# A routed layer between two attention layers: its halves and its values move between the engines' programs

## What was changed

On every engine the steps of tile 0 are issued ahead of those of tile 1 between the narrow layers and the wide slots. VectorE does tile 0's gate and output sums first, then all four key parts of tile 1; the masking ("shifted") comes after the first wide maximum, the sums and values of tile 1 go into slot 0, and every later step of tile 1 up to "normed" one slot later than it was. Two steps that tile 0 has left (moments and normalisation of its elements 4 to 7) go into slots 1 and 2. Tile 1's values use other PSUM banks (3, 4, 2, 3), among them the bank of the wide outputs and those of the wide transposed probabilities. For elements 0, 1 and 2 the wide keys are written to SBUF by ScalarE in four instructions per unit, where VectorE did it in one. The `keep_busy` products in this stretch go from 47 to 18. GpSimd's scaling of x for tile 0 waits for tile 0's "x1n".

```diff
@@ -1139,11 +1139,12 @@
 
     def __init__(self, nc, ctx, ps_all, sb, X):
         self.nc, self.sb, self.X, self.ps_all = nc, sb, X, ps_all
-        self.ev, self.nth = [], None
+        self.ev, self.order = [], []
         for tile in range(NT):
-            ev, self.nth = counted(
+            products = ("k0 k1 k2 k3 v0 v1 v2 v3", "k0 k1 v0 v1 k2 k3 v2 v3")[tile]
+            ev, nth = counted(
                 nc, ctx, f"tile{tile}",
-                tensor="gathered_act gathered_dve dense_mask k0 k1 k2 k3 v0 v1 v2 v3 attended_t projected x1n_t "
+                tensor=f"gathered_act gathered_dve dense_mask {products} attended_t projected x1n_t "
                        "hidden ff scattered0 scattered1",
                 scalar="u_ready tokens_sb selT_ready exps attended_sb x1n_sb hidden_sb0 hidden_sb1 tanhs0 tanhs1 "
                        "normed_act",
@@ -1154,6 +1155,7 @@
                        "v_late v_fours v_twos v_sum attended x1 squares2 square_sum2 mean_square2 x1n cubed0 cubed1 "
                        "inner0 inner1 gated0 gated1 x2 spread_x2 y0 stats0 var0 y1 shift stats1 var1 normed_dve")
             self.ev.append(ev)
+            self.order.append(nth)
         self.once, self.nth_once = counted(nc, ctx, "once", tensor="biases", scalar="biases_spread biases_sb",
                                            pool="d_bias later_biases key_mask")
         big, spare = sb["big"][:], sb["VW"][:].rearrange("p r w -> p (r w)")
...
@@ -1168,6 +1170,12 @@
     PARTS = [slice(j, min(j + 4, KC)) for j in range(0, KC, 4)]
     HALVES = slice(0, FF // 2), slice(FF // 2, FF)
 
+    def product_bank(self, tile, step, part):
+
+
+        at = (3, 4, 2, 3)[part] if tile == 1 and step == "values" else (0 if tile else 5) + part % 2
+        return self.ps_all[:, at, :]
+
     def rows(self, tile):
         return slice(tile * 128, (tile + 1) * 128)
...
@@ -1207,13 +1215,16 @@
             for part in parts:
                 if step == "keys" and part >= 2:
                     pe.wait_ge(ev[f"k{part - 2}_prod"], nth[f"k{part - 2}_prod"])
-                if step == "values" and part < 2:
+                if step == "values" and part == 0 and tile == 1:
+                    pe.wait_ge(self.once["biases_sb"], self.nth_once["biases_sb"])
+                if step == "values" and part < 2 and tile == 0:
                     pe.wait_ge(ev[f"k{part + 2}_prod"], nth[f"k{part + 2}_prod"])
-                if step == "values" and part >= 2:
-                    pe.wait_ge(ev[f"v{part - 2}_prod"], nth[f"v{part - 2}_prod"])
+                if step == "values" and part >= 2 and (tile == 0 or part == 3):
+                    before = 0 if tile == 1 else part - 2
+                    pe.wait_ge(ev[f"v{before}_prod"], nth[f"v{before}_prod"])
                 js = self.PARTS[part]
                 for j in range(js.start, js.stop):
-                    last = nc.tensor.matmul((a, b)[part % 2][:, (j - js.start) * D:(j - js.start + 1) * D],
+                    last = nc.tensor.matmul(self.product_bank(tile, step, part)[:, (j - js.start) * D:(j - js.start + 1) * D],
                                             self.repeat[:, j, :], source, start=True, stop=True)
                 last.then_inc(ev[f"{step[0]}{part}"], 1)
         if step == "attended":
...
@@ -1259,16 +1270,24 @@
 
         if b % 4 == 0:
             done = "normed_act" if b % NB < 4 else "normed_dve"
-            eng.wait_ge(self.ev[b // NB][done], self.nth[done])
+            eng.wait_ge(self.ev[b // NB][done], self.order[b // NB][done])
+
+    def keys_read(self, pe):
+
+        pe.wait_ge(self.ev[1]["k3_prod"], self.order[1]["k3_prod"])
+
+    def values_read(self, pe):
+
+        pe.wait_ge(self.ev[1]["v3_prod"], self.order[1]["v3_prod"])
 
     def late_bank_free(self, pe, slot):
 
-        if slot in (0, 1, 4, 5, 6):
-            done = {0: "x1", 1: "hidden_sb1", 4: "x2", 5: "y0", 6: "y1"}[slot]
-            pe.wait_ge(self.ev[1][done], self.nth[done])
+        if slot in (1, 2, 4, 5, 6):
+            done = {1: "x1", 2: "hidden_sb1", 4: "x2", 5: "y0", 6: "y1"}[slot]
+            pe.wait_ge(self.ev[1][done], self.order[1][done])
 
     def scalar(self, act, tile, step):
-        nc, sb, ev, nth, rows = self.nc, self.sb, self.ev[tile], self.nth, self.rows(tile)
+        nc, sb, ev, nth, rows = self.nc, self.sb, self.ev[tile], self.order[tile], self.rows(tile)
...
@@ -1520,6 +1541,7 @@
             last.then_inc(ev["normed_dve"], 1)
 
 
+KEYS_BY_SCALAR = (0, 1, 2)
...
@@ -1561,18 +1583,16 @@
         free = PT_ps[:, 0, :]
         keep_busy(nc, sb, free, 6)
         layer.tensor(pe, 0, "normed")
+        layer.tensor(pe, 0, "hidden")
         layer.tensor(pe, 1, "gather")
-        layer.tensor(pe, 0, "hidden")
         layer.tensor(pe, 1, "mask")
-        keep_busy(nc, sb, free, 12)
+        keep_busy(nc, sb, free, 2)
+        layer.tensor(pe, 0, "second")
+        keep_busy(nc, sb, free, 6)
+        layer.tensor(pe, 0, "scatter", 0, 1)
         layer.tensor(pe, 1, "keys", 0, 1)
+        layer.tensor(pe, 1, "values", 0, 1)
         keep_busy(nc, sb, free, 4)
-        layer.tensor(pe, 0, "second")
-        layer.tensor(pe, 1, "keys", 2)
-        keep_busy(nc, sb, free, 4)
-        layer.tensor(pe, 0, "scatter", 0, 1)
-        layer.tensor(pe, 1, "keys", 3)
-        keep_busy(nc, sb, free, 9)
 
         def scores(b, u, p):
             pe.wait_ge(q_ready, 2 * b + u + 1)
@@ -1626,16 +1646,16 @@
             b, n, r, z = i + LEAD, i + 1, i - 1, i - LAG
             if has(i):
                 scores(i, 1, p)
-            if i == -1:
-                layer.tensor(pe, 1, "values", 0, 1)
             if has(n):
                 pe.wait_ge(xt_ready, n + 1)
                 if i >= B - 4:
                     pe.wait_ge(follow["freed"]["turned"], i - (B - 4) + 1)
                 project(sb["d_q"], n, q, 0, bank_a, q_done)
-            if i == 0:
+            if i == -1:
+                layer.tensor(pe, 1, "keys", 2)
+            if i == 1:
                 layer.tensor(pe, 1, "projected")
-            if i == 1:
+            if i == 2:
                 layer.tensor(pe, 1, "hidden")
             if has(z):
                 pe.wait_ge(v_ready, 2 * r + 1)
@@ -1647,18 +1667,24 @@
                 if i >= B - 3:
                     pe.wait_ge(follow["freed"]["projected"], i - (B - 3) + 1)
                 project(sb["d_k"], n, q, 0, bank_c, k_done)
+                if i == -1:
+                    layer.tensor(pe, 1, "keys", 3)
             if has(r):
                 transpose_probs(r, 1)
             if has(n):
                 after(pe, y_ready, i - 1)
+                if i == 0:
+                    layer.tensor(pe, 1, "values", 3)
                 project(sb["d_q"], n, q, 1, bank_b, q_done)
+                pe.wait_ge(q_ready, 2 * n + 1)
                 if i == -1:
-                    layer.tensor(pe, 1, "values", 2, 3)
-                pe.wait_ge(q_ready, 2 * n + 1)
+                    layer.keys_read(pe)
+                    scores(n, 0, q)
+                    layer.tensor(pe, 1, "values", 2)
                 project(sb["d_k"], n, q, 1, bank_a, k_done)
             if has(r):
                 values(r, 0, q)
-            if has(n):
+            if has(n) and i != -1:
                 scores(n, 0, q)
             if has(i):
                 if has(n):
@@ -1674,6 +1700,8 @@
                     pe.wait_ge(follow["freed"]["projected"], 3)
                 nc.tensor.matmul(bank_c[:], sb["xT"][:, p, :], sb["d_v"][:, 512:1024], start=True, stop=True)\
                     .then_inc(v_done, 1)
+            if i == 0:
+                layer.values_read(pe)
             if has(i):
                 transpose_probs(i, 0)
             if has(b):
@@ -1685,13 +1713,11 @@
                 nc.tensor.transpose(bank_a[:, 0:S], X[:, b, :], sb["ident"][:]).then_inc(xt_done, 1)
             if has(r):
                 values(r, 1, q)
-            if i == -1:
-                keep_busy(nc, sb, PT_ps[:, 0, :], 5)
-                layer.tensor(pe, 1, "attended")
-                keep_busy(nc, sb, PT_ps[:, 0, :], 7)
-            if i in (0, 3, 4, 5):
+            if i in (0, 1, 3, 4, 5):
                 pe.wait_ge(v_ready, 2 * i + 2)
             if i == 0:
+                layer.tensor(pe, 1, "attended")
+            if i == 1:
                 layer.tensor(pe, 1, "normed")
             if i == 3:
                 layer.tensor(pe, 1, "second")
@@ -1763,6 +1789,15 @@
                                             bias=sb["d_qbs"][:, pair:pair + 1], scale=sb["d_qs"][:, pair:pair + 1])
             last.then_inc(q_ready, 1)
 
+        def keys_out(n, q, c):
+            act.wait_ge(k_done, 2 * n + c + 1)
+            after(act, s_done, 2 * (n - 2) + c + 1)
+            for e in range(HP):
+                pair = HP * c + e
+                last = nc.scalar.activation(keys[:, q, pair, :], (bank_c, bank_a)[c][:, e * S:(e + 1) * S], ACT.Identity,
```

(65 more changed lines are left out.)

## What the kernel has to compute

```python
def L0_ffn(x, ...):                      # 16 heads of 8, CAP = 0.125 of the positions
    weights = (x @ router_w)[..., 0] + router_b[0]
    topv, topi = jax.lax.top_k(weights, k)            # k = 16 of 128
    sel_idx = jnp.sort(topi[:, :kc], axis=1)          # kc = 15 tokens of each batch element
    x_sel = x[bidx, sel_idx]
    hn = rmsnorm(x_sel, ln1)
    q, kk, v = rope(heads(hn @ wq), pos_sel), rope(heads(hn @ wk), pos_sel), heads(hn @ wv)
    a = softmax(einsum('bhqd,bhkd->bhqk', q, kk) / sqrt(hd) + m_sel[:, None])
    o = einsum('bhqk,bhkd->bhqd', a, v).transpose(0, 2, 1, 3).reshape(b, kc, d) @ wo
    x1 = x_sel + o
    x2 = x1 + gelu(rmsnorm(x1, ln2) @ w1) @ w2
    return zeros_like(x).at[bidx, sel_idx].set(x2 * w_sel[..., None]) + x * (1.0 - sel_mask)[..., None]

def L1_attn(x, ...):                     # 16 heads of 64
    Q, K, V = ((x @ W.T + b).reshape(B, N, 16, 64) for W, b in ((Wq, bq), (Wk, bk), (Wv, bv)))
    w = softmax(einsum('bnhd,bmhd->bhnm', Q, K) * (SCALE * adaptive_scale)[None, :, None, None])
    y = x + (einsum('bhnm,bmhd->bnhd', w, V).reshape(B, N, 1024) @ Wo.T + bo)
    return (y - mean(y)) / sqrt(var(y) + EPS) * gamma + beta

x = _layernorm(x + L0_ffn(x, ...))
x = _layernorm(x + L1_attn(x, ...))
```

## The kernel as it stood

| | |
|---|---|
| time, median of 3 runs | 665.03 us (662.85 to 665.21) |
| profiled execution: its time / span of the core | 663.18 us / 661.4 us |
| TensorE matmul busy / weight load busy | 565.1 us (85%) / 452.6 us (68%) |
| VectorE busy | 511.2 us (77%) |
| ScalarE busy | 385.6 us (58%) |
| GpSimd busy | 294.3 us (44%) |
| first and last start of the maxima of the wide scores (L1860, x32) | 278.6 and 507.2 us |

### One profiled run, no edit

The page is one execution under the profiler, slowest core; times in us unless marked ns, Lnnn a source line. Parts: engine busy times, 40 slices in busy tenths (PEclk is TensorE's granted clock), DMA queues, the critical chain, the costliest instruction groups (busy, mean ns, idle before and its releaser), DMA issues. The chain is left out here.

```text
span 661.4 us, 19240 instructions
## 1 busy us (share of the span) xinstructions
PE 565.1 (85%) x7498; PEld 452.6 (68%) x7504; DVE 511.2 (77%) x1206; ACT 385.6 (58%) x818; POOL 294.3 (44%) x501
## 2 busy tenths in 40 slices
PE   4588989999998779779999999999998768998860
PEld 3366777677666665658888887888886657777750
DVE  8568888778986788866888888767767587888547
ACT  2578766566653411356656676666776357867543
POOL 2225566565432330124444555464556445443325
PEclk9689999999998999889999999999999799999995
DMA  5545843222210000000000000000001123111002
GB/s 146 168 144 166 226 133 99 58 76 65 57 43 2 1 1 1 1 1 1 1 1 1 2 1 1 1 2 1 1 1 49 49 58 93 54 50 43 2 1 64
DMA packets 43097, 30.91 MB, mean 47 GB/s; under 512 B 2816, under 2 KB 41728, under 8 KB 42368
## 3 DMA queue, kind: packets, MB, share of 16 engines
q1 hardware_dynamic: 42576, 29.39, 15.4%
q10 hardware_dynamic: 432, 0.29, 0.3%
HBM read 9.49 MB, written 1.05 MB: 16 GB/s over the span
## 5 line engine op out<-in xcount | busy, mean ns | idle before, releaser
L913 DVE TENSOR_REDUCE mx<-banks 128x8 f32<-128x1024 f32 x96 | 117.1, 1220 | 42.9 <-PE banks L461 42.8
L1991 POOL TENSOR_TENSOR P<-P,rinv 128x1024 f32<-128x1024 f32 x32 | 60.8, 1901 | 72.1 <-DVE rinv L1872 72.1
L1611 PE MATMUL banks<-xT,loaded_last 128*128 128x128 f32 x512 | 66.8, 279 | 1.9 <-ACT VW L1291 0.8
L1611 PEld LDWEIGHTS banks<-xT,loaded_last 128*128 128x128 f32 x512 | 61.2, 193 | 4.3 <-issue 2.0
L746 ACT ACTIVATE P<-banks 128x1024 f32<-128x1024 f32 x48 | 49.4, 1030 | 24.0 <-PE banks L479 24.0
L746 ACT ACTIVATE PT<-banks 128x1024 f32<-128x1024 f32 x48 | 49.3, 1027 | 23.5 <-PE banks L479 23.2
L1051 POOL TENSOR_TENSOR ve<-mv,eps 128x1 f32<-128x1 f32 x48 | 9.1, 189 | 116.7 <-DVE mv L966 116.7
L1761 ACT ACTIVATE QW<-banks,d_qbs,d_qs 128x128 f32<-128x128 f32 x128 | 48.1, 460 | 17.2 <-PE banks L1611 17.2
L479 PE MATMUL banks<-big,minus 64*128 64x128 bf16 x768 | 55.0, 220 | 0.0
L1753 ACT ACTIVATE PT<-banks 128x1024 f32<-128x1024 f32 x32 | 32.8, 1024 | 34.9 <-PE banks L1592 34.9
L1868 DVE TENSOR_REDUCE rsum<-P 128x8 f32<-128x1024 f32 x32 | 39.0, 1218 | 16.9 <-ACT P L1748 16.7
(11 more groups left out here) (348 smaller groups left out, 1620.4 us busy)
## 6 DMA issues: line engine op xcount, KB each, us to landing
KW<-big SPq DMA_DIRECT2D x102, 128.0 KB, 2.4
VW<-big SPq DMA_DIRECT2D x42, 128.0 KB, 2.4
loaded_last<-in_last_dram SPq DMA_DIRECT2D x2, 768.0 KB, 4.8
loaded_late<-in_late_dram SPq DMA_DIRECT2D x1, 1026.0 KB, 5.5
loaded_late<-in_late_dram SPq DMA_DIRECT2D x1, 1025.5 KB, 5.7
ctx<-in_ctxT_dram SPq DMA_DIRECT2D x1, 1024.0 KB, 5.2
QW<-in_repeat_dram SPq DMA_DIRECT2D x1, 1024.0 KB, 5.6
kmask<-in_mask_BxS_ik_dram SPq DMA_DIRECT2D x1, 1024.0 KB, 5.2
```

Of the source, the lines that this page charges most:

```text
L913: nc.vector.tensor_reduce(sb["mx16"][:, :, 4 * g:4 * g + 4], S_ps.rearrange("p j (e k) -> p j e k", k=S), op=ALU.max, axis=AX.X).then_inc( ...
L1611: last = nc.tensor.matmul(bank[:, e * S:(e + 1) * S], weight[:, pair * 128:(pair + 1) * 128], sb["xT"][:, q, :], start=True, stop=True)
L1991: nc.gpsimd.tensor_tensor(sb["P"][:, u, :, :], sb["P"][:, u, :, :], bc(sb["rinv"][:, u, :], 2, S), ALU.mult).then_inc(p_ready, 1)
```

## Timing with the edit

Faster: a run takes 0.64% less time than it did.

| | before | changed |
|---|---|---|
| time, median of 9 runs each | 665.45 us (662.85 to 668.27) | 660.54 us (657.42 to 665.50) |
| ratio, with its 95% interval | | 0.9936 (0.9908 to 0.9964) |
| profiled execution: its time / span | 663.18 / 661.4 us | 657.71 / 655.9 us |

The account below looks back on a forecast made before the run. The prediction took one chain through VectorE's program, from tile 0's norm to the first wide maximum, as the bound; 9 us gained minus 2.5 us lost in slots 0 and 1 gave 6.5 us less, 658.5 us, range 654.5 to 663.0.

Parts of the forecast that it names:

- The start of the slots 9 us earlier: Between narrow layers and wide slots: VectorE's first wide maximum starts at about 269.5 us instead of 278.55, 9 us earlier.
- statistics 3.5 us earlier: Before the wide slots: tile 0's statistics are ready for ScalarE at 261 us instead of 264.6, about 3.5 us earlier.
- a chain of 8.5 us in place of 14: From tile 0's statistics through normalisation, transposition, projections and scores to the first wide maximum: 8.5 us instead of 14.
- 1.5 us more in slot 0: Slot 0, already full on VectorE, loses the key write but gets values and their sums: 1.5 us added.
- 1 us more in slot 1: Slot 1 waits for TensorE and ScalarE, and ScalarE gets about 3 us more of keys: 1 us added.
- The later slots keep their length: Slots after slot 1 were claimed to stay as long as before, adding nothing to the time.
- The sum: Over the changed stretch: 9 us gained minus 2.5 us given back, 6.5 us less, for 658.5 us.
- The clock, counted within the range: TensorE, with 18 unread products instead of 47, may idle longer and drop clock more often; no separate size given.
- The way to the other side: Values in slot 0 hold PSUM banks, slots 0 to 2 each grow about 4 us, time 668 us; slower given 0.07.

## Looking back

### Why the time fell by 4 us, and where the prediction was right and wrong

The main cause of the outcome: the wide slots start earlier. With the halves' steps reordered and the keys on ScalarE, VectorE's first maximum of the wide scores comes 23.49 us after tile 0's normed tokens in place of 33.05, and by slot 1 the changed kernel is 9.9 us ahead (a slot is counted from VectorE's first row sums in it). The new order alone, with the keys left on VectorE, brings that maximum to 27.16 us, the keys on ScalarE alone to 31.98 us. Then 5.8 us are lost again, 4.9 of them in slots 2 and 3, because tile 1's gate on VectorE stands ahead of a wide maximum that TensorE waits for. With the gate behind that maximum, and nothing else moved, the ratio to the kernel before was 0.9878 (0.9819 to 0.9936), where the changed kernel has 0.9936 (0.9908 to 0.9964), and slots 2 and 3 took 29.58 us in place of 34.57. That run has only 4 executions, and its interval touches the other one. With the keys left on VectorE the same move of the gate took the ratio from 1.0026 (1.0003 to 1.0050) to 0.9963 (0.9940 to 0.9985), and there the intervals lie apart.

- **The start of the slots 9 us earlier: right.** It was put together from statistics 3.5 us earlier (3.83 measured) and a chain of 8.5 us in place of 14 from there to the first maximum (8.24 in place of 13.97). The normed tokens took 0.29 us in place of 1.91 once GpSimd's scaling waited for them, as predicted. The Trainium skill, "Advanced Engine Details and Errata", section "VectorE Performance Modes", says that VectorE's second SBUF port is shared with GpSimd, and that GpSimd's instructions and those of VectorE that use both ports hinder each other; this case's trace agrees, since the step took 1.91 us where it ran beside a GpSimd operation of 1.90 us, and 0.29 us where it ran ahead of that operation. Not foreseen was that 1.2 us are lost again at once: the first row sums come 4.79 us after the first maximum in place of 3.60, behind ScalarE's write of the second unit's keys, and 3.59 us with the keys back on VectorE.
- **1.5 us more in slot 0: wrong sign.** Slot 0 became 1.52 us shorter, 13.83 in place of 15.35 us. The prediction counted VectorE's work in the slot, which was busy for 12.53 of 14.40 us, as if that were its length. The kernel before with the keys on ScalarE alone has a slot 0 of 13.12 us, and the changed kernel with the keys back on VectorE has 15.34: it is the key write on VectorE, which stands between the maxima and holds back the next scores, that makes this slot long. The larger part of the difference, by these traces, is TensorE's clock about that wait: with the keys on VectorE TensorE waits 2.44 and 1.97 us, and slot 0 has a granted clock of 0.89 in both kernels, where it has 1.00 with the keys on ScalarE. In the kernel before three groups of products behind the wait took 4.95 us in place of 3.19.
- **1 us more in slot 1: right in size by luck,** 0.91 us in the profiled executions. The reason given was ScalarE's added keys. With the keys back on VectorE slot 1 was no shorter, 15.37 us at a clock of 1.00, and the kernel before with the keys on ScalarE alone has 0.42 us more in it. In the changed kernel the granted clock of this slot was 0.89, after TensorE had waited 1.93 us ahead of the second unit's scores, and two other executions with the same wait took 16.5 us.
- **"The later slots keep their length": the step that failed.** They do from slot 4 on. Slot 2 took 2.23 us more and slot 3 2.65 us more. The diff showed that the gate moves from the head of slot 2 to a place ahead of the next maximum, and the prediction did not price it. It costs twice. Ahead of the maximum its 3 us are on the chain, which is 2.3 us of slot 2; GpSimd runs beside it, so that its first two instructions take 2.41 us, as they did at the head of the slot in the kernel before, and behind the maximum all four take 1.5 us. And TensorE waits 3.08 us, after which its clock was 0.50 in the window from 322 to 326 us, the lower of its two levels (1.2 and 2.4 GHz). With 11 unread products in that wait slot 3 took 14.33 us at full clock in place of 16.98, in one trace; the median of that kernel was 660.61 us, no lower. The Trainium skill, "TensorE: Matmul & The Clock Gate", section "What's actually happening", says that only these two levels occur and that idleness brings the lower one; the rows agree, as scores of 1.16 us took 2.08 us.
- **The sum.** Predicted 9 - 1.5 - 1 = 6.5 us less. Measured in the traces 9.9 us by slot 1, then -0.9, -2.2 and -2.7: 4.1 us less. The time, 660.54 us, lies within the range of 654.5 to 663.0 in part by luck: slot 0, priced 3 us too high, made up for most of the 4.9 us of two slots that were not priced.
- **The clock, counted within the range:** the granted clock was no lower where unread products were taken away; between the statistics and the first maximum it was 1.00 with them at 18 and 0.88 with them at 47. It was lower in slots 1, 2 and 3, 0.89, 0.96 and 0.84 in place of 1.00, and 1.00 in slots 2 and 3 once the gate stood behind the maximum.
- **The way to the other side,** slots 0 to 2 longer by 4 us each, did not happen: slot 0 was shorter, slot 1 0.9 us and slot 2 2.2 us longer.

Whether the two parts of the change gain more together than apart is not shown. The keys on ScalarE alone gave 0.9965 (0.9938 to 0.9993), the new order alone, with the gate behind, 0.9963 (0.9940 to 0.9985), both with the gate behind 0.9878. The point values multiply to 0.9928; the interval of the third is too wide to call the difference shown by the times. In the traces moving the keys brings the first maximum forward by 3.67 us in the new order, where the keys on VectorE make it wait 3.33 us for the second unit's product, and by 1.07 us in the old order, where a wait of 2.5 us for value products stands ahead of it either way. From the normed tokens to the row sums of slot 4 the keys on ScalarE are worth 2.89 us in the old order, 2.90 us in the new one, and 4.54 us in the new one with the gate behind, where one of the two traces has a slot 1 of 16.53 us at a clock of 0.79 and the other a slot 0 of 17.03 us at 0.85.

Open: the changed kernel with the keys back on VectorE took 6.1 us more by its median and 2.9 us more in the changed stretch of the trace. With unread products in TensorE's wait the median did not move, though slot 3 of the trace was 2.65 us shorter. Behind the same wait of TensorE, 3.07 or 3.08 us, slot 3 took 16.98 us in the changed kernel, 16.62 us with the moments and normalisation put back ahead of the slots, and 15.60 us with the keys back on VectorE. One trace of each kernel does not tell how often an execution has the lower clock in which slot. Nor does a run separate the steps of the new order: only the 1.62 us of the normed tokens can be told from the rest.

### What to carry to other kernels

When steps of a side job are placed in the slots of a software pipeline, what counts is not how full the engine is in that slot but whether the engine would wait at that place of its program, and who waits for what stands behind it. Both the normalisation and the gate stood ahead of a wide maximum in slot 2. The normalisation's 2.65 us cost nothing, since VectorE would have waited 2.53 us there for TensorE; the gate's 3 us filled no wait and cost 5.0 us in two slots against the place behind the maximum. Put such steps where the engine waits anyway, or behind the last result that another engine waits for. A write out of PSUM that belongs to a later unit, and stands ahead of an earlier unit's step in program order, can be worth giving to another engine: here it brought the first maximum 3.67 us forward. The other engine has an order too, and the first row sums lost 1.2 us of it.

### What the runs showed of the hardware

With the same instructions of TensorE, slot 1 took 15.07 and 15.08 us in two traces (clock 0.89) and 16.49 and 16.53 us in two others (clock 0.79), all after the same wait of TensorE at the end of slot 0. In one of the latter, queries' and keys' projections of 8 products took 2.03 and 2.04 us and the transposition of the probabilities 1.91 us. In two kernels that are the same up to slot 2, those with the keys on VectorE and the gate ahead of the maximum or behind it, the same wait of 2.15 us at the start of slot 0 was followed by scores of 1.16 us in the one and 2.08 us in the other:

```profile
277.05 1.16 PE L1604 MATMUL banks<-KW,QW 64*128 64x128 f32 x16 [2.15 <-DVE P L1895]
277.88 2.08 PE L1604 MATMUL banks<-KW,QW 64*128 64x128 f32 x16 [2.15 <-DVE P L1895]
```

So behind one and the same wait the clock was lower for a different time in different executions, and 1.4 us of a stage's length is not the kernel's. The stretches outside, which no kernel here changed, took between 564.2 and 570.0 us in eight traces; a difference of two spans is worth less than the difference of two stages between fixed marks.
